# The end of a fused spectral-mixer and FFN kernel: other PSUM banks for the last tile's projection, its last part in two halves of 512 columns, and tail buffers inside the h buffer

**Profiler page.** The page is one execution under the profiler, slowest core; times in us unless marked ns, Lnnn a source line. Parts: engine busy times, 40 slices in busy tenths (PEclk is TensorE's granted clock), DMA queues, the critical chain, the costliest instruction groups (busy, mean ns, idle before and its releaser), DMA issues.

```text
span 1471.7 us, 24798 instructions; the slowest of 8 cores (1453.4 to 1471.7 us)
## 1 busy us (share of the span) xinstructions
PE 1279.7 (87%) x8592; PEld 831.7 (57%) x8592; DVE 1018.5 (69%) x1418; ACT 691.0 (47%) x1308; POOL 52.6 (4%) x91
## 2 busy tenths in 40 slices
PE   2879888976354689999999999999999999999976
PEld 1445545543232367667577577576675675775732
DVE  7478768568588436776767767767767767767663
ACT  6545645423455266356355264363462553653600
POOL 3400101000000000000000000000000000000000
PEclk9989999999555798999999999999999999999988
DMA  8976754865675390121121121221211211211202
GB/s 201 219 202 183 193 174 168 170 198 168 213 271 203 101 307 2 34 96 44 58 87 55 62 86 38 79 73 37 94 58 48 90 51 58 87 51 51 72 32 76
DMA packets 49032, 165.21 MB, mean 112 GB/s; under 512 B 6413, under 2 KB 8526, under 8 KB 44814
## 3 DMA queue, kind: packets, MB, share of 16 engines
q1 hardware_dynamic: 37214, 136.11, 28.4%
q0 software_dynamic: 11696, 27.53, 8.9%
HBM read 132.94 MB, written 42.21 MB: 119 GB/s over the span
## 4 chain that ended last, share of the span: by engine, by line
PE 69%; DVE 10%; DMA 9%; DVEq 5%; issue 3%; ACT 2%; SPq 1%; POOL 0%; another core or an unknown queue 0%; ACTq 0%; POOLq 0%
PE psA L893 30%; PE psB L911 28%; DMA gow<-gwT 3%; DMA hg_s<-Hg 3%; PE psA L752 2%; PE psB L781 2%; DVE wq L1013 1%; DVEq L1194 1%; PE psB L928 1%; DMA xa_t<-x 1%; PE psA L610 1%; DMA wst<-wpjP 1%; DVE Hg L1264 1%; DVEq L1000 1%; DVEq L1237 1%
## 5 line engine op out<-in xcount | busy, mean ns | idle before, releaser
L893 PE MATMUL psA<-xqT_t,WfcT 128*128 128x256 bf16 x4096 | 460.4, 275 | 7.8 <-ACT xqT_t L1464 4.9
L893 PEld LDWEIGHTS psA<-xqT_t,WfcT 128*128 128x128 bf16 x4096 | 403.4, 99 | 66.8 <-issue 8.5
L911 PE MATMUL psB<-WpjT,hq_t 128*128 128x512 bf16 x1920 | 421.7, 379 | 0.0
L911 PEld LDWEIGHTS psB<-WpjT,hq_t 128*128 128x128 bf16 x1920 | 186.7, 98 | 216.7
L1474 ACT ACTIVATE h_t<-psA,bfc_t 128x256 f32<-128x256 f32 x512 | 215.0, 473 | 194.8 <-PE psA L893 188.7
L1061 DVE TENSOR_TENSOR acc_t<-acc_t,ab_t 128x512 bf16<-128x512 bf16 x224 | 95.3, 425 | 149.3 <-ACT ab_t L1485 140.8
L1083 DVE TENSOR_TENSOR hq_t<-h_t,rsb_t 128x2048 int16<-128x2048 f32 x64 | 146.5, 2289 | 63.0 <-PE psB L911 60.6
L1485 ACT ACTIVATE ab_t<-h_t 128x512 bf16<-128x512 f32 x256 | 160.3, 632 | 5.4 <-DVE acc_t L1061 5.4
L1490 ACT ACTIVATE xa_t<-xa_t,nmr_t,rstd_t 128x1024 f32<-128x1024 f32 x32 | 39.6, 1238 | 127.5 <-DMA xa_t<-x 127.5
L1464 ACT CAST xqT_t<-psA 128x512 bf16<-128x512 f32 x56 | 30.1, 589 | 122.6 <-PE psA L873 122.6
L1087 DVE TENSOR_TENSOR hq_t<-hq_t,scb_t 128x2048 bf16<-128x2048 int16 x64 | 78.4, 1225 | 6.2 <-issue 0.4
(11 more groups left out here) (148 smaller groups left out, 1338.5 us busy)
## 6 DMA issues: line engine op xcount, KB each, us to landing
xt<-x SPq DMA_DIRECT2D x32, 512.0 KB, 7.6
wst<-wfcP SPq DMA_DIRECT2D x16, 1024.0 KB, 10.0
wst<-wpjP SPq DMA_DIRECT2D x16, 1024.0 KB, 6.8
xa_t<-x SPq DMA_DIRECT2D x32, 512.0 KB, 3.5
x_t<-x SPq DMA_DIRECT2D x32, 512.0 KB, 3.5
out<-x_t SPq DMA_DIRECT2D x32, 512.0 KB, 2.6
wfc_s<-wq SPq DMA_DIRECT2D x16, 512.0 KB, 8.5
wpj_s<-wq SPq DMA_DIRECT2D x16, 512.0 KB, 6.0
```

Source lines behind the costliest of these rows:

```text
L893: last = e.matmul(psA.ap()[:, 512 * (q % 4) + TT * r: 512 * (q % 4) + TT * r + TT], WfcT.ap()[:, 1024 * t + 128 * s:1024 * t + 128 * s + 128],
L911: last = e.matmul(bankB(2 * a + nh), hq_t.ap()[:, TT * t + 128 * a:TT * t + 128 * a + 128], wp4[:, 8 * nh:8 * nh + 8, t, :], start=(t == 0 ...
```

**Starting point.**

| what | value |
|---|---|
| time, median of 3 runs | 1477.84 us (1474.41 to 1544.27) |
| the profiled execution, slowest core | 1471.7 us span (cores 1453.4 to 1471.7) |
| TensorE matmul busy | 1279.7 us (87%) |
| VectorE busy | 1018.5 us (69%) |
| ScalarE busy | 691.0 us (47%) |
| 1416 to 1434 us of the span | 18.00 us, TensorE busy 7.46, VectorE 15.70, ScalarE 2.05 |
| 1434 to 1441 us | 7.00 us, TensorE busy 3.46, VectorE 0.13, DMA share 0.46 |
| 1441 to 1462 us | 21.00 us, TensorE busy 21.00, VectorE 7.54 |
| 1462 to 1472 us | 10.00 us, TensorE busy 0.13, VectorE 4.96, ScalarE 1.02 |

**Task.**

```python
xn = _layernorm(x)                                # x: (8, 4096, 1024) float32
s = mixer(xn)        # chunks of 64 tokens: rfft, attention on the 4 low modes, causal conv
                     # and gate on the high ones, then irfft over all modes
h = lowprec_linear(xn, w_fc, b_fc, 3, 32)         # 1024 -> 4096, blocks of 32 quantized
h = gelu(h)
g = _silu(lowprec_linear(h, w_proj, b_proj, 3, 32))   # 4096 -> 1024
return x + s * g
```

**Modification.** The last tile's two sub-tiles are 30 and 31. Sub-tile 30 is accumulated in the first two banks of psA; sub-tile 31 in the first two banks of psB, first all 32 steps of its columns 0 to 511, then all of its columns 512 to 1023. Its y, tanh, u, v, o passes and its store are made in two halves too. The transforms of sub-tiles 28 to 31 lie in the second halves of psA and psB. The tanh buffers of sub-tiles 28 to 31, the x rows of 30 and 31 and the modes of 29 to 31 lie in `h_t`, and the transform of sub-tile 29 moves from the projection of the tile before into that of the last tile. The modes of 29 to 31 have a semaphore each, and are issued after the second integer pass over the last tile's `h_t`.

```diff
     def y_slot(n):
-        ps = psA if n >= NSUB - 4 else psB
-        return ps.ap()[:, 1024 * (n % 2):1024 * (n % 2) + 1024]
+        if n == NSUB - 2:
+            return psB.ap()[:, 1024:2048]
+        if n >= NSUB - 4:
+            return psA.ap()[:, 1024:2048]
+        return psB.ap()[:, 1024 * (n % 2):1024 * (n % 2) + 1024]
+
+    def th_end(n):
+        k = 3584 + 1024 * (n - (NSUB - 4))
+        return h_t.ap()[:, k:k + 1024]
+
+    def x2s(n):
+        if n >= NSUB - 2:
+            k = 1536 + 1024 * (n - (NSUB - 2))
+            return h_t.ap()[:, k:k + 1024]
+        return x2_t[n % 2].ap()
+
+    def hms(n):
+        if n >= NSUB - 3:
+            k = 512 * (n - (NSUB - 3))
+            return h_t.ap()[:, k:k + 512].bitcast(BF16)
+        return Hm.ap()
...
         for i in range(NT):
             if i + 2 < NT:
                 load_x(e, 2 * i + 4)
+            if i == NT - 1:
+                break
             if i >= 1:
                 n = 2 * i - 2
                 load_hm(e, n + 1)
@@ -456,18 +479,30 @@
                 load_x2(e, n + 3)
             if i + 2 < NT:
                 load_x(e, 2 * i + 5)
-        load_hm(e, NSUB - 1)
+        e.wait_ge(v_int, 4 * NT - 2)
+        for n in (NSUB - 3, NSUB - 2, NSUB - 1):
+            load_hm(e, n)
+            if n >= NSUB - 2:
+                e.dma_start(out=x2s(n), in_=x_h[128 * n:128 * n + 128, :]) \
+                    .then_inc(x2t_ld, 16)
+        store_out(e, NSUB - 4)
+        store_out(e, NSUB - 3)
         store_out(e, NSUB - 2)
-        store_out(e, NSUB - 1)
+        for hf in range(2):
+            e.wait_ge(v_out, NSUB + hf)
+            e.dma_start(out=out_h[128 * NSUB - 128:128 * NSUB, 512 * hf:512 * hf + 512],
+                        in_=x2s(NSUB - 1)[:, 512 * hf:512 * hf + 512]) \
+                .then_inc(out_st[1], 16)
         e.wait_ge(out_st[0], 16 * NSUB // 2)
-        e.wait_ge(out_st[1], 16 * NSUB // 2)
+        e.wait_ge(out_st[1], 16 * (NSUB // 2 + 1))
...
     def load_hm(e, n):
         k, a = n // 2, n % 2
-        if n >= 1:
+        if 1 <= n < NSUB - 3:
             e.wait_ge(t_y, n)
-        rows = Hm.ap()
+        rows = hms(n)
+        hm_ld = hmt_ld[n - (NSUB - 3)] if n >= NSUB - 3 else hm_ld0
         e.dma_start(out=rows[0:58, :], in_=hg_s[k, 58 * a:58 * a + 58, 0:D]) \
             .then_inc(hm_ld, 16)
         for h in range(2):
...
     def pe_irfft(e, n):
-        e.wait_ge(hm_ld, 96 * (n + 1))
+        if n < NSUB - 3:
+            e.wait_ge(hm_ld0, 96 * (n + 1))
+        else:
+            e.wait_ge(hmt_ld[n - (NSUB - 3)], 96)
         if n < NSUB - 4:
             e.wait_ge(v_u, n + 1)
-        elif n < NSUB - 2:
+        elif n == NSUB - 4:
             e.wait_ge(s_gelu, 16 * NT)
+        elif n == NSUB - 3:
+            e.wait_ge(v_vf, n)
+        elif n == NSUB - 2:
+            e.wait_ge(v_u, n)
         else:
-            e.wait_ge(v_vf, n - 1)
+            e.wait_ge(v_vf, NSUB - 2)
         for hf in range(2):
             last = e.matmul(y_slot(n)[:, 512 * hf:512 * hf + 512], Wv.ap(),
-                            Hm.ap()[:, 512 * hf:512 * hf + 512], start=True, stop=True)
+                            hms(n)[:, 512 * hf:512 * hf + 512], start=True, stop=True)
         last.then_inc(t_y, 1)
...
     def pe_proj_last(e):
         wp4 = WpjT.ap().rearrange("p (c j n) -> p c j n", c=16, n=64)
-        for a in range(2):
-            e.wait_ge(v_u, 2 * NT - 3 + a)
+
+        def part(a, t, nh):
+            return e.matmul(psy(NSUB - 2 + a)[:, 512 * nh:512 * nh + 512],
+                            hq_t.ap()[:, TT * t + 128 * a:TT * t + 128 * a + 128],
+                            wp4[:, 8 * nh:8 * nh + 8, t, :],
+                            start=(t == 0), stop=(t == 31))
+
+        for t in range(32):
+            if t % 8 == 0:
+                e.wait_ge(v_hq, 4 * (NT - 1) + t // 8 + 1)
+            if t == 26:
+                pe_irfft(e, NSUB - 3)
+            part(0, t, 0)
+            last = part(0, t, 1)
+        last.then_inc(t_last, 1)
+        e.wait_ge(v_u, NSUB - 3)
+        for nh in range(2):
             for t in range(32):
-                if a == 0 and t % 8 == 0:
-                    e.wait_ge(v_hq, 4 * (NT - 1) + t // 8 + 1)
-                if t == 20:
-                    pe_irfft(e, NSUB - 2 + a)
-                for nh in range(2):
-                    last = e.matmul(bankB(2 * a + nh),
-                                    hq_t.ap()[:, TT * t + 128 * a:TT * t + 128 * a + 128],
-                                    wp4[:, 8 * nh:8 * nh + 8, t, :],
-                                    start=(t == 0), stop=(t == 31))
+                if nh == 0 and t == 16:
+                    pe_irfft(e, NSUB - 2)
+                if nh == 1 and t == 10:
+                    pe_irfft(e, NSUB - 1)
+                last = part(1, t, nh)
             last.then_inc(t_last, 1)
...
             pe_proj_chunk(e, i, 2)
             if i + 2 < NT:
                 pe_xtr(e, 2 * i + 5)
-            else:
-                pe_irfft(e, 2 * i + 1)
             pe_proj_chunk(e, i, 3)
...
     def psy(n):
-        return psB.ap()[:, 1024 * (n % 2):1024 * (n % 2) + 1024]
+        if n == NSUB - 2:
+            return psA.ap()[:, 0:1024]
+        return psB.ap()[:, 1024 * (n % 2):1024 * (n % 2) + 1024] if n < NSUB - 1 \
+            else psB.ap()[:, 0:1024]
     def dve_y(e, n):
         if n >= NSUB - 2:
-            e.wait_ge(t_last, n - NSUB + 3)
+            e.wait_ge(t_last, 1)
         else:
             e.wait_ge(t_pjc, 4 * (n // 2) + 4)
         e.scalar_tensor_tensor(psy(n), psy(n), 0.5, bpj_t.ap(), op0=AluOpType.mult,
                                op1=AluOpType.add).then_inc(v_y, 1)
+    def ths(n):
+        return th_end(n) if n >= NSUB - 4 else th_t.ap()
+
     def dve_u(e, n):
         e.wait_ge(s_th, n + 1)
-        e.scalar_tensor_tensor(th_t.ap(), th_t.ap(), 1.0, psy(n), op0=AluOpType.add,
+        e.scalar_tensor_tensor(ths(n), ths(n), 1.0, psy(n), op0=AluOpType.add,
                                op1=AluOpType.mult).then_inc(v_u, 1)
         e.drain()
     def dve_t1(e, n):
         e.wait_ge(t_y, n + 1)
-        e.wait_ge(x2_ld[n % 2], 16 * (n // 2 + 1))
-        e.scalar_tensor_tensor(y_slot(n), x2_t[n % 2].ap(), rstd_t.ap()[:, n:n + 1], y_slot(n),
+        if n >= NSUB - 2:
+            e.wait_ge(x2t_ld, 32)
+        else:
+            e.wait_ge(x2_ld[n % 2], 16 * (n // 2 + 1))
+        e.scalar_tensor_tensor(y_slot(n), x2s(n), rstd_t.ap()[:, n:n + 1], y_slot(n),
                                op0=AluOpType.mult, op1=AluOpType.add)
         e.drain()
     def dve_v(e, n):
-        e.scalar_tensor_tensor(th_t.ap(), y_slot(n), nmr_t.ap()[:, n:n + 1], th_t.ap(),
+        e.scalar_tensor_tensor(ths(n), y_slot(n), nmr_t.ap()[:, n:n + 1], ths(n),
                                op0=AluOpType.add, op1=AluOpType.mult).then_inc(v_vf, 1)
         e.drain()
...
         n = NSUB - 4
         dve_t1(e, n)
-        dve_t1(e, n + 1)
         dve_y(e, n)
         dve_y(e, n + 1)
-        for n in (NSUB - 4, NSUB - 3):
-            dve_u(e, n)
-            dve_v(e, n)
-            dve_o(e, n)
-        for n in (NSUB - 2, NSUB - 1):
-            dve_t1(e, n)
-            dve_y(e, n)
-            dve_u(e, n)
-            dve_v(e, n)
-            dve_o(e, n)
+        dve_u(e, n)
+        dve_v(e, n)
+        dve_o(e, n)
+        dve_t1(e, n + 1)
+        dve_u(e, n + 1)
+        dve_v(e, n + 1)
+        dve_o(e, n + 1)
+        n = NSUB - 2
+        dve_t1(e, n)
+        dve_y(e, n)
+        dve_u(e, n)
+        dve_v(e, n)
+        dve_o(e, n)
+        dve_t1(e, n + 1)
+        for hf in range(2):
+            dve_end(e, hf)
+
+    def dve_end(e, hf):
+        n = NSUB - 1
+        c = slice(512 * hf, 512 * hf + 512)
+        th, x2 = th_end(n)[:, c], x2s(n)[:, c]
+        e.wait_ge(t_last, 2 + hf)
+        e.scalar_tensor_tensor(psy(n)[:, c], psy(n)[:, c], 0.5, bpj_t.ap()[:, c],
+                               op0=AluOpType.mult, op1=AluOpType.add).then_inc(v_y, 1)
+        e.wait_ge(s_th, n + 1 + hf)
+        e.scalar_tensor_tensor(th, th, 1.0, psy(n)[:, c], op0=AluOpType.add,
+                               op1=AluOpType.mult)
+        e.drain()
+        e.scalar_tensor_tensor(th, y_slot(n)[:, c], nmr_t.ap()[:, n:n + 1], th,
+                               op0=AluOpType.add, op1=AluOpType.mult)
+        e.drain()
+        e.tensor_tensor(x2, x2, th, op=AluOpType.add).then_inc(v_out, 1)
...
     def act_th(e, n):
         e.wait_ge(v_y, n + 1)
-        if n >= 1:
+        if 1 <= n < NSUB - 4:
             e.wait_ge(v_out, n)
-        e.activation(th_t.ap(), psy(n), AF.Tanh).then_inc(s_th, 1)
+        e.activation(ths(n), psy(n), AF.Tanh).then_inc(s_th, 1)
...
-        for n in range(NSUB - 4, NSUB):
+        for n in range(NSUB - 4, NSUB - 1):
             act_th(e, n)
+        n = NSUB - 1
+        for hf in range(2):
+            c = slice(512 * hf, 512 * hf + 512)
+            e.wait_ge(v_y, NSUB + hf)
```

(9 more changed lines are left out.)

**Forecast.** The last stretch is bound by order, not an engine: with both TensorE waits removed, VectorE ends at 1450.7 instead of 1468.7, everything else staying. That is 18 us less, 1.2%: 1459.5 us, range 1452 to 1469.

**Outcome.** The edit saved 1.3% of the run time.

| | before | after |
|---|---|---|
| time, median | 1477.84 us (the 3 runs above; a fourth took 1550.09) | 1459.43 us (1455.47 to 1528.64, 4 runs) |
| the undisturbed runs | 1474.41, 1477.84 us | 1455.47, 1457.13, 1461.72 us |
| median of these | 1476.13 us | 1457.13 us |
| ratio to the kernel before | | 0.9871, 95% interval 0.9848 to 0.9893 |
| span of the profiled execution, slowest core | 1471.7 us | 1453.9 us |

The kernel became 1.3% faster (1.1 to 1.5%), less than 2%. For the kernel before these are only two. In the later set, in which the experiments ran, the kernel before had twelve of them, 1469.67 to 1477.48 us with a median of 1472.10; against that median 1457.13 us is 15.0 us, or 1.0%, less.

A forecast was written before the change was run, and what follows sets the result against it.

The forecast's parts named there:

- Both TensorE waits go: Last tile: idles of 10.55 and 3.54 us vanish; TensorE starts at 1416.0, runs about 29 us and ends at 1445.
- the twenty early loads: Strongest counter-case: loads run against one another, land behind the third chunk and stall each inverse transform over 3.54 us; time 1482 us.
- VectorE sets the end after that: Kernel end: VectorE's chained passes from 1419.6, not TensorE's end at 1445, set the end at 1450.7 instead of 1468.7.
- The last whole-width t1: VectorE's chain after three full outputs: third output ends near 1441.9, this pass at 1443.3.
- The size of the waits removed: TensorE before the change: 10.55 us for PSUM, then 3.54 us for mode rows, whose load took 6.05 us to land.
- the clock after the wait: TensorE behind its idle: no term given; only the idles of 10.55 and 3.54 us were counted.
- The two half-width chains: VectorE's end, after the last t1 at 1443.3: about 3.6 us each, the second after the first, ending at 1450.7.
- The store's fixed latency stays: Final store after the last pass: its fixed latency was taken as unchanged.

**Why the prediction was right in the main, and the step that failed.**

The main cause of the measured gain: TensorE no longer stands still in front of the last tile. Before, the last tile's projection waited for two banks of psB until VectorE's u pass of an older sub-tile had read them, and TensorE idled 10.55 us on every core. All kernels are compared here by their end stretch, from the start of the last integer pass of the quantization to the end of the last o pass (49.74 us before, 35.13 after, medians of 8 cores). With only the old banks put back into the changed kernel, the stretch grew from 35.13 to 46.51 us, and the ratio to the kernel before rose to 0.9972 (0.9957 to 0.9987).

**Both TensorE waits go: right.** The prediction said that 128 products and three transforms would run in 29 us and end at 1445; they took 29.08 us and ended at 1445.25. Its fear, that the twenty early loads would run late and stall the transforms, did not come true: no transform waited.

**VectorE sets the end after that: right.** The last whole-width t1 was forecast to end at 1443.3; it ended at 1443.66. With one transform moved eight products ahead, the stretch fell from 35.13 to 33.93 us while TensorE's last product ended at the same 28.81 us into it, which shows it.

**The size of the waits removed: this step failed.** The prediction took "3.54 us more until the mode rows land", and the 6.05 us from their last issue to landing, from the slowest core of one execution, and let all 18 us of the gain rest on it. On the seven other cores the same wait was 0.83 to 1.41 us (median 1.33), and the rows landed 4.42 to 5.10 us after their last issue. These rows of TensorE's timeline are of the kernel before, core 1:

```profile
1416.68 11.67 PE L928 MATMUL psB<-WpjT,hq_t 128*128 128x512 bf16 x40 [10.55 <-DVE th_t L1104]
1429.18 0.59 PE L795 MATMUL psA<-Hm,Wv_sb 128*128 128x512 bf16 x2 [0.83 <-DMA Hm<-lo_s]
1429.61 13.98 PE L928 MATMUL psB<-WpjT,hq_t 128*128 128x512 bf16 x64
```

Against this core the one that the prediction read lost 1.54 us by the later landing (6.05 instead of 4.51) and 1.56 us by a slower transform and slower products behind it (1.01 and 15.12 us instead of 0.59 and 13.98); its stretch was 3.08 us longer. Why its rows landed late is open. With the final store, the end fell from 52.7 to 37.5 us on the median core, by 15.2 us, and by 18.1 us only on the core that the prediction read.

The early loads, the part that removes this wait, are worth 4.9 us with the banks free: with only the old loads put back into the changed kernel, the stretch was 40.06 us instead of 35.13. In the kernel before they would have brought little, as the old banks hid most of the wait (0.83 to 1.41 us of it were left on seven cores). With the old banks and early loads the stretch was only 3.2 us shorter than before, and 1.6 of these come from TensorE's first product, which started 8.89 instead of 10.45 us into the stretch because one t1 pass had moved behind the u pass that it waits for.

**A term put at nothing: the clock after the wait.** The prediction counted idle time alone. These busy times by stretch have the granted clock third from the end of each row; the first three are of the kernel before, core 1, the last of the changed kernel, core 3:

```profile
1416.68:1420.98 4.30, 4.30 (x11) 1.51 (x12) 2.99 (x3) 1.02 (x1) 0.00 (x0) 0.50 0.24 96
1420.98:1425.28 4.30, 4.30 (x18) 1.78 (x17) 3.10 (x3) 0.00 (x0) 0.00 (x0) 0.82 0.49 172
1429.98:1434.28 4.30, 4.30 (x22) 1.96 (x20) 1.26 (x1) 0.00 (x0) 0.00 (x0) 1.00 0.54 157
```

```profile
1416.17:1420.47 4.30, 4.30 (x21) 1.96 (x20) 3.94 (x3) 0.00 (x0) 0.00 (x0) 1.00 0.07 27
```

Behind 10.55 us of idle this core ran at 0.50 of its clock (1.2 of 2.4 GHz), then came back. So 40 products took 11.67 us where 40 at full clock take 8.8: 2.9 us. On six others they took 11.48 to 11.64 us, on the slowest core 10.51. For the median core the account is 10.55 of idle, 1.3 of mode wait and 2.8 of slow products, less 0.43 for a transform that the change moved into the stretch: 14.2, against 14.4 measured for the last product's end. The lost time entered the forecast only because that placed the new end absolutely (1445, at the full rate) instead of adding up idle times. The Trainium skill ("TensorE: Matmul & The Clock Gate", What's actually happening) says that the throttled clock is the default and activity lifts it; the rows at 0.50 behind the wait and 1.00 in the changed kernel's last tile agree. The same page (Wait — 56ns, not 53.3ns?) states 215.7 ns for a 512-column product at full clock; the trace has 13.81 us for 64, 215.8 ns each.

**Two terms missed in opposite directions.** The two half-width chains were forecast at 3.6 us each and measured 3.8 and 4.0: a pass over 512 columns took 0.69 to 0.75 us, not half of 1.22 to 1.28, and the second tanh was awaited 1.07 us. From the start of the stretch to the last o pass the forecast had 34.6 us, measured 35.13. "The store's fixed latency stays" was wrong the other way: from the last o pass to the end of the span it took 2.99 us with a last store of 1024 columns and 2.37 with one of 512. Together the forecast for the end was 37.6 us, and 37.5 were measured; that they cancel is luck. In all the halves bring 0.8 us, most of it by the store: with the last sub-tile in one piece the stretch was 35.32 instead of 35.13 us.

**The forecast of 1459.5 us** met a median of 1459.43 us, and this agreement is in part luck. That median counts a run of 1528.64 us; without it the median is 1457.13. The forecast starts from 1477.84, a median that counts a run of 1544.27 (and 18 us less than it is 1459.8, not 1459.5). The undisturbed medians, 1476.13 and 1457.13 us, lie 19.0 us apart, where 18 were forecast.

One thing stays open. The ratio's interval (1.1 to 1.5%) asks for 15.8 us or more, and the end of the kernel accounts for 15.2 on the median core and 18.1 on one slow core, and the transform that left the stretch ahead for 0.43 more. But this ratio rests on two runs of the kernel before, 1474.41 and 1477.84 us. Twelve later ones have a median of 1472.10 us, 15.0 above the changed kernel's 1457.13, which is what the median core gives. That the first two were high is not shown, as the changed kernel did not run beside the twelve, and which core is the slowest is set by work ahead of the stretch, whose start varies by up to 15 us over the cores of one execution.

**What to carry to other kernels.**

At the end of a kernel, ask which buffer each engine waits for and whether banks or buffers of a finished stage lie dead beside it. Two free PSUM banks brought 11.4 us with the early loads in place, and loading early into dead memory 4.9 with the banks free; the two overlap, and together with the halves they brought 15.2. Count what a wait costs after it too (1.7 to 2.9 us of slow products behind 8.56 and 10.55 us of idle), and read a wait on all cores before it goes into the sum. Once the feeding engine runs through, splitting the last piece pays only if the engine behind it has slack: here 0.8 us of 15.2, while moving one two-product transform ahead brought 1.2.

**What the runs showed of the hardware.**

- The end of the changed kernel takes the same time on all 8 cores within 0.02 us (35.12 to 35.14), where it was 49.4 to 52.6 us while a DMA and the clock stood on the path.
- Behind an idle of 3.54 us on the slowest core of the kernel before, the transform took 1.01 us instead of 0.59 and the next 64 products 15.12 instead of 13.98, at a granted clock of 0.73 in their first 4.30 us. Behind idles of 0.83 to 1.41 us on the seven other cores both took their usual length.
- The same idle of 10.55 us was not followed by the same loss: 40 products behind it took 11.48 to 11.67 us on seven cores and 10.51 on the eighth, where the granted clock was 0.59 in the first 4.30 us and 1.00 in the next.
- VectorE's t1 pass in two banks of psA took 1.28 us with TensorE writing the other two, the same as in the kernel before with TensorE idle. The Trainium skill ("PSUM — Partial Sum Buffer", Summary: rules for kernel authors) says to target a different bank when PSUM is read while a product runs; this pass does, and lost nothing by it. No run here reads from the running product's bank.
